# Two layers of a decoder in one block: merged instruction streams, state-space kernel products later, memory at fixed places

## The chip, the cores and the metric

The kernel runs on one core of one Trainium2 chip. The metric is the device time of one launch in microseconds (us). The kernel is written by hand, engine by engine: TensorE (PE) multiplies, VectorE (DVE), ScalarE (ACT) and GpSimd (POOL) compute, SyncE (SP) starts most transfers. Engines meet only by semaphores and at the end of each block.

## The reference, cut to what matters

Six layers act on `x` of shape (2, 512, 128); each ends with `x = layernorm(x + layer(x))`. Two of them are touched:

- **Layer 1**, linear attention: q, k, v = x @ w_attn, 16 heads of 8, q and k through elu+1; causal sums of k v and of k; `y = num / den`, then `@ w_proj`.
- **Layer 2**, cross attention with a state-space filter. Scores of each token against 77 context rows in 4 heads; the 32 largest of each row are kept (`top_k`) and go through a softmax; the mean over heads weights the context values to `c_t`. From `c_t @ W_film_in` and `W_film_out` come scales and shifts. Then

```
x = layernorm(x_text, g_norm_in, b_norm_in)
x = x * (1.0 + mod_gate * scale_in) + mod_gate * shift_in
y = s4d(x, log_dt, A_re, A_im, C_re, C_im, D_skip)
y = y * (1.0 + mod_gate * scale_out) + mod_gate * shift_out
xt = x_text + y
h = layernorm(xt, g_ffn, b_ffn)
xt = xt + gelu(h @ W1 + b1) @ W2 + b2
return layernorm(xt, g_norm_out, b_norm_out)
```

`s4d` is a causal convolution of length 512 per channel, done by a cosine and sine transform, a product with the transformed filter (the kernel K) and the transform back. K depends on the weights alone: `K = 2 Re sum_n dC_n exp(dtA_n * l)`, for 64 modes and 512 lags. Layers 3 to 6 (two mixtures of experts, gated attention, cross attention) are as they were.

## The kernel before

The 1024 tokens are 8 groups (`g`) of 128, four groups to each half (`b`, one of the two batches). `program` (at the end of the file) calls one function per layer. Each function opens a block of its own; at its end all engines meet, and then the next block starts.

**Layer 1**, `linear_attention` (L343 to L675). PE's order is written out in `order()`: features of half 0 and 1, then score, gather and project for each group. DVE masks, divides and adds in the same rhythm. Filter work is strewn in by `StateSpaceKernel`: ACT makes the angles of the near and far waves, their sines and the sizes (exponentials); DVE takes fractions at g = 1, 2, 4, 5; POOL multiplies the near wave with weights and sizes in `near_product` (L843). After the last group DVE runs `far_product` twice (L863) and then the layernorms of both halves (`Norm.dve`, L185). `Norm.dve` hands its variance to ACT and waits for the root (`Norm.act`, L214).

**Layer 2**, `cross_attention_ssm` (L901). DVE: a setup (wide keys, masks, constants from a bank), `norm_in(0)`, then for each group `select(g)`, the choice of the 32 largest by 32 small instructions, and `invert(g)`, the reciprocal of the sum. Between a choice and its `invert` stand three steps on other engines: POOL `shift(g)`, ACT `exp(g)`, POOL `weigh(g)`; after `invert`, POOL `average(g)` makes the mean over heads. The DVE loop always runs `select(g + 1)` ahead of `invert(g)`. `norm_in(1)` stands after g = 3, `film_of(0)` after g = 4, `multiply(0)` at g = 7. PE runs all scores first, then the filter's taps (`StateSpaceKernel.multiply`), their transform (`kernel_re`, `kernel_im`), and then this list:

```
order = [("mean", 0), ("film", 0), ("forth", 0), ("mean", 1), ("back", 0), ("film", 1), ("back_end", 0),
         ("forth", 1), ("up", 0), ("back", 1), ("back_end", 1), ("down", 0), ("up", 1), ("down", 1)]
```

`forth` and `back` are the transforms of a half (64 multiplications each; `back` and `back_end` are the two parts of the way back). `film_of` makes four banks of scales and shifts, `up_of` and `down` are the two matrices of the feed-forward part. A `Ring` gives each result a PSUM bank by a list of banks; PE must wait in `claim` until the bank's last use is drained. The banks of `mean`, `film` and `forth` of half 0 are 7, 0, 1, 2 in turn.

**Loads.** SP sends all that `send` has put on `core.to_load`. The wave tables (`load_waves`, four of 1 MB) go out at the start of the block of layer 2.

Of the kernel before, what the change touches and what calls it, by code (L numbers as in the profile page):

```python
# [9 lines left out]
U8 = mybir.dt.uint8  # L10
# [95 lines left out]
class Core:  # L106
# [33 lines left out]

    def issue_loads(self, sp):
# [10 lines left out]


# [73 lines left out]
KEPT = ("ident", "rows", "cols", "head_of", "ctxT")  # L227
CROSS = ("ca_wk", "ca_wv", "ca_wq", "ca_wo")


def load_all(core, x):
# [16 lines left out]
             ("xa", "mask_text", None, U8, None)]  # L248

    plan += [("ea", "sim", None, F32, None),  # L250
             ("ea", "causal_bias", None, F32, None),
             ("ea", "w_qkv", None, F32, None),
             ("ea", "w_o", [P, NE // 2, P], F32, io["w_o"].rearrange("(j e) d c -> (e d) j c", e=2))]
    for name in CROSS:
        core.resident(name, list(io[name].shape))
    for place in (core.ctx, core.experts, core.early):
        if place is core.experts:
            core.w_high, core.w_low = (core.tile(f"w_qkv_{n}", [P, NE // 2, 3 * HD], F32R, place) for n in ("high", "low"))
            core.ident16, core.bias16 = (core.tile(n, [P, P], BF16, place) for n in ("ident16", "bias16"))
            core.size = core.tile("x_size", [P, NT + NE], F32, place)  # L260
            core.gates = core.nc.dram_tensor("ea_gates", [NE, B, T], F32, kind="Internal").ap()
            core.rounded, core.w_split = core.sem("ea_operands_rounded"), core.sem("ea_weights_split")
        for group, name, *rest in plan:
            own = core.ctx if name in KEPT else core.experts if group == "ea" else core.early
            if group != "x" and own is place:
                shape, dt, _ = rest
                core.resident(name, shape or list(io[name].shape), dt, place)
    for name in ("taps", "kernel_re", "kernel_im"):
        core.resident(name, [P, LT, P], F32, core.early)
    core.resident("far", [P, P, LA], F32, core.early)  # L270
    core.resident("near", [P, P, LB], F32, core.early)
    send(core, [p if p[0] == "x" else (p[0], whole(core.tiles[p[1]]), io[p[1]] if p[4] is None else p[4])
                for p in plan])
    core.to_load_first = [p for p in core.to_load if p[0] == "ssk"]
    core.to_load = [p for p in core.to_load if p[0] != "ssk"]


def load_waves(core):

    plan = []  # L280
    for group, names in (("kernel_dft", ("cos_lag", "sin_lag")), ("dft", ("cos_half", "sin_half"))):
        for name in names:
            core.resident(name, [P, LT, T], F32, core.early)
            plan.append((group, core.tiles[name][:, :, :], core.io[name].rearrange("(l p) f -> p l f", p=P)))
    send(core, plan)
# [13 lines left out]
def load_gated(core):  # L299
# [8 lines left out]
    send(core, plan)  # L308


def load_last(core):
# [16 lines left out]
    send(core, plan)  # L328


def send(core, plan):

    counts = {}
    for group, _, _ in plan:
        counts[group] = counts.get(group, 0) + 16
    for group, n in counts.items():
        core.loaded[group] = (core.sem(f"{group}_loaded"), n)
    core.to_load += plan
# [4 lines left out]
def linear_attention(core, x, out):  # L343

    nc = core.nc
# [4 lines left out]
    with ExitStack() as ctx:  # L350
        def sb(name, shape, dt=F32):
            return core.tile("lin_" + name, shape, dt, ctx)

        def sem(name):
            return ctx.enter_context(nc.semaphore("lin_" + name))

        w_attn, w_proj = core.tiles["w_attn"], core.tiles["lin_w_proj"]
        ident, causal = core.tiles["ident"], core.tiles["causal"]
        head_of = core.tiles["head_of"]
        xT = sb("xT", [P, NT, P])  # L360
        qT = sb("qT", [P, NT, P])
        kT = sb("kT", [P, NT, P])
        k_rows = sb("k_rows", [P, NT, P])
        v_pad = sb("v_pad", [P, NT, STRIPS, SH * DIAG])
        one_pad = sb("one_pad", [P, SH * DIAG])
        ones = sb("ones", [P, P])
        tiny = sb("tiny", [1, P])
        strip_head = sb("strip_head", [P, SH])
        same_head = sb("same_head", [P, 2, P])
        exp_of = sb("exp_of", [P, 2, 512])  # L370
        relu_of = sb("relu_of", [P, 2, 512])
        q_strip = sb("q_strip", [P, 2, SH, P])
        scores = sb("scores", [P, 2, STRIPS, SH, P])
        state = sb("state", [P, 2, 2, P])
        den = sb("den", [P, 2, P])
        yT = sb("yT", [P, 2, P])
        res = sb("res", [P, NT, P])

        features = []
        for b in range(B):  # L380
            lo, hi = HT * b, HT * b + HT
            features += [(f"q{b}", qT[:, lo:hi], P), (f"k{b}", kT[:, lo:hi], P),
# [31 lines left out]
        def strip(r):  # L414
            return slice(SW * r, SW * r + SW)
# [3090 lines left out]
```

## Time and profile before

| | |
|---|---|
| device time, three runs | 641.32 us median (638.82 to 647.11) |
| span of the profiled execution | 647.5 us, first to last instruction |
| mean granted TensorE clock | 0.858 of full speed |
| busy share of the span | PE 73%, DVE 68%, ACT 41%, POOL 35% |

The profiled execution is one execution; its span is the only time of its own that is given, and it stands 6.2 us (1.0%) above the median of the three timed runs. A line of a timeline says: start in us, length in us, engine, line of the kernel, operation, result and operands, count, and in brackets how long the engine had been idle and what released it.

### The profile page before, as it was taken

To read this page: it belongs to the slowest core of one execution; us is meant where nothing else is said; L and a number is where in the kernel's file an instruction comes from. 1 tells how busy PE (TensorE), PEld (TensorE's weight loads), DVE (VectorE), ACT (ScalarE), POOL (GpSimd) and SP (SyncE) were. 2 spreads that over 40 slices of the span, in tenths; PEclk is the share of its full clock that TensorE was granted. 3 is DMA by queue.
4 is the path that set the end of the run, shared out by engine and by line. 5 is a ranking of instruction groups with operands and counts; after the bars stand their busy time and mean duration, and the time that the engine had idled before them with its cause. 6 is when DMAs were issued, how large, how long until landed. Compare 5 with 4: busy or idle time off the path is not lost. (4 is left out here: it accounts for less than half of the span.)

```text
span 647.5 us, 11995 instructions
## 1 busy us (share of the span) xinstructions
PE 470.4 (73%) x4136; PEld 361.4 (56%) x4136; DVE 442.5 (68%) x1480; ACT 268.0 (41%) x657; POOL 226.7 (35%) x265
## 2 busy tenths in 40 slices
PE   4698326484599776987776568978679888699980
PEld 2365213363477455766663457766367744398870
DVE  4879678999654677656385779995478547156626
ACT  5699612120013433654113636652256422265621
POOL 3231931445632002656000423140274136335530
PEclk9989857586799787999896896988979979799966
DMA  8100024100000022570000000000374101511121
GB/s 274 58 3 1 1 74 187 34 2 2 0 1 1 1 66 63 110 155 2 1 0 2 1 1 2 3 1 1 141 305 112 26 1 44 140 47 37 41 92 33
DMA packets 27966, 33.38 MB, mean 52 GB/s; under 512 B 4945, under 2 KB 21057, under 8 KB 27394
## 3 DMA queue, kind: packets, MB, share of 16 engines
q1 hardware_dynamic: 25970, 29.13, 15.3%
q0 software_dynamic: 1504, 3.15, 1.4%
q8 instruction: 34, 0.56, 0.4%
q10 hardware_dynamic: 432, 0.33, 0.2%
q14 instruction: 26, 0.21, 0.1%
HBM read 26.44 MB, written 6.16 MB: 50 GB/s over the span
## 5 line engine op out<-in xcount | busy, mean ns | idle before, releaser
L1789 POOL TENSOR_TENSOR ea_scaled_rows<-ea_scaled_rows 128x768 f32<-128x768 f32 (+2 forms) x24 | 27.7, 1156 | 62.1 <-ACT ea_scaled_rows L1716 60.9
L3209 POOL DMA_INDIRECT em_results<-em_y_slot,slot_rows x31 | 29.6, 956 | 37.1 <-DVE em_y_slot L3336 31.1
L219 ACT ACTIVATE norm_log<-norm_var 128x4 f32<-128x4 f32 x20 | 4.1, 205 | 86.4 <-DVE norm_var L197 86.4
L3080 PE MATMUL banks<-em_slotT,em_weights 128*128 128x128 f32 x248 | 36.0, 290 | 4.6 <-ACT em_weights L2972 2.8
L3080 PEld LDWEIGHTS banks<-em_slotT,em_weights 128*128 128x128 f32 x248 | 32.2, 202 | 6.9 <-issue 6.9
L1716 ACT ACTIVATE ea_scaled_rows<-banks,ea_gate 128x192 f32<-128x192 f32 x64 | 23.4, 418 | 25.0 <-PE banks L38 25.0
L2360 POOL TENSOR_TENSOR ga_to_end<-ga_cum 128x512 f32<-128x512 f32 x8 | 8.8, 1094 | 62.9 <-DVE ga_to_mid L2422 62.9
L3327 DVE SCALAR_TENSOR_TENSOR em_innerT<-banks,em_bias_of,em_soft 128x128 f32<-128x128 f32 x62 | 18.7, 343 | 15.5 <-ACT em_soft L3151 13.6
L3151 ACT ACTIVATE em_soft<-banks,em_bias_of 128x128 f32<-128x128 f32 x62 | 19.4, 366 | 17.6 <-PE banks L3080 13.1
L577 POOL TENSOR_TENSOR lin_q_strip<-lin_qT,lin_strip_head 128x512 f32<-128x512 f32 x8 | 12.2, 1525 | 35.0 <-PE banks L458 25.3
L2747 POOL TENSOR_TENSOR ca_prob<-ca_prob,ca_most 128x1232 f32<-128x1232 f32 x8 | 18.0, 2248 | 17.6 <-DVE ca_most L2800 17.6
L1672 PE MATMUL banks<-w_o,ea_mixed 128*128 128x128 f32 x128 | 17.7, 297 | 5.7 <-DVE ea_mixed L1910 5.7
L2151 PE MATMUL banks<-ga_q_mid,ga_k_mid 64*128 64x128 f32 x128 | 13.0, 359 | 11.8 <-DVE ga_k_mid L2432 6.7
L3092 PE MATMUL banks<-em_down,em_innerT 128*128 x124 | 19.4, 280 | 2.8 <-DVE em_innerT L3327 2.3
L1219 POOL TENSOR_TENSOR xa_prob<-xa_score,xa_top 128x308 f32<-128x308 f32 x8 | 5.6, 703 | 44.0 <-DVE xa_left L1316 44.0
L3204 POOL DMA_INDIRECT em_slots<-em_sent,em_where x16 | 15.6, 975 | 13.9 <-DVE em_where L3278 9.4
L1316 DVE MATCH_REPLACE8 xa_left<-xa_top,xa_left 128x77 f32<-128x77 f32 x96 | 20.3, 224 | 0.0
L1672 PEld LDWEIGHTS banks<-w_o,ea_mixed 128*128 128x128 f32 x128 | 16.3, 207 | 6.8 <-issue 3.8
L1877 DVE SCALAR_TENSOR_TENSOR ea_acc<-banks,ea_gate,ea_acc 128x192 f32<-128x192 f32 x24 | 10.0, 417 | 13.4 <-PE banks L38 13.2
L2151 PEld LDWEIGHTS banks<-ga_q_mid,ga_k_mid 64*128 64x128 f32 x128 | 11.2, 256 | 13.0 <-issue 11.6
L3092 PEld LDWEIGHTS banks<-em_down,em_innerT 128*128 128x128 f32 x124 | 16.2, 191 | 3.9 <-issue 3.6
L2659 PE MATMUL banks<-ident,ca_prob 128*77 128x128 f32 x128 | 17.7, 293 | 1.0 <-ACT ca_prob L2711 0.7
(505 smaller groups left out, 1526.0 us busy)
## 6 DMA issues: line engine op xcount, KB each, us to landing
em_up<-in_em_up SPq DMA_DIRECT2D x3, 1536.0 KB, 11.7
ea_wide<-ea_gates SPq DMA_DIRECT2D x4, 1024.0 KB, 16.5
em_down<-in_em_down SPq DMA_DIRECT2D x3, 768.0 KB, 13.1
em_slots<-slot_rows SPq DMA_DIRECT2D x1, 2108.0 KB, 10.8
w_qkv<-in_w_qkv SPq DMA_DIRECT2D x1, 1536.0 KB, 7.5
slot_rows<-em_slots SPq DMA_DIRECT2D x1, 1360.0 KB, 9.4
cos_lag<-in_cos_lag SPq DMA_DIRECT2D x1, 1024.0 KB, 5.6
sin_lag<-in_sin_lag SPq DMA_DIRECT2D x1, 1024.0 KB, 8.0
```

The source lines that it names most:

```text
L1316: ins = dve.match_replace(left[:, k, hh], top[:, k, r, hh], src[:, k, hh], SELECTED)
L1672: ins = pe.matmul(o.ps[:, i * P:(i + 1) * P], mixed[:, n % NX, i], t["w_o"][:, j], start=(j == 0 and i == 0), stop=(j == PAIRS - 1), skip_ ...
L1716: ins = act.activation(scaled_rows[:, g % 2, j - 1 + n], s.ps[:, n * QKV:(n + 1) * QKV], ACT.Copy, scale=gate[:, g, e:e + 1])
L1789: step(pool.tensor_tensor(scaled_rows[:, k, 0:n], scaled_rows[:, k, 0:n], scaled_rows[:, k, n:2 * n], ALU.add))
L2151: pe.matmul(both[n].ps[:, p * P:(p + 1) * P], k_mid[own(n), k, p], q_mid[own(n), k, p], start=True, stop=True, skip_group_check=True)
L2659: ins = pe.transpose(s.ps[0:G, i * P:(i + 1) * P], p[:, 4 * n + i], ident[:, :])
L2747: pool.tensor_tensor(p, p, spread(most[:, g % AHEAD], 2, [P, H, G]), ALU.subtract).then_inc(shifted, 1)
L3080: ins = pe.matmul(s.ps[:, k * P:(k + 1) * P], weights[:, n % NW, k // 2, k % 2 * P:(k % 2 + 1) * P], slotT[:, n], start=True, stop=True, s ...
L3092: ins = pe.matmul(s.ps[:, 0:P], innerT[:, n % NW, j], down_all[:, bass.ds(e, 1), j, :], start=(j == 0), stop=(j == 1))
L3151: act.activation(soft[:, n % NW, j], s.ps[:, j * P:(j + 1) * P], ACT.Silu, bias=bias_of[:, j, n:n + 1]).then_inc(soft_ready, 1)
L3209: pool.indirect_dma_start(core.results[:, :], bass.IndirectOffsetOnAxis(ap=slot_rows[:, s, P:P + 1].bitcast(U32), axis=0), y_slot[:, s % N ...
L3327: dve.scalar_tensor_tensor(innerT[:, n % NW, j], s.ps[:, HE + j * P:HE + (j + 1) * P], bias_of[:, 2 + j, n:n + 1], soft[:, n % NW, j], ALU ...
```

## The change

One function, `first_layers`, opens one block for layers 1 and 2. The two layer functions now return small pieces (one per stage and engine), and `first_layers` lists them engine by engine.

- **DVE.** Layernorm of half 0 of layer 1 stands inside the loop of layer 1, after g = 5; half 1's after the loop. `far_product` follows `norm_in(0)`. `invert(3)` stands ahead of `select(4)`, `invert(7)` right after `invert(6)`. `multiply(0)` and `combine(0)` stand ahead of `select(7)`, and `modulate(0)` and the layernorm behind it ahead of `film(1)`.
- **ACT.** The first layernorm root stands ahead of the sines; the second between the two halves of the far sizes.
- **PE.** Scores, filter work and transforms are mixed; `back(0)` is in one piece ahead of `mean(1)`, `up(0)` ahead of `forth(1)`, `down(0)` ahead of `back(1)`.
- **POOL.** `near_product` as before; `scale(0)` and `skip(0)` at g = 4; `shift(4)` behind `average(3)`; the pieces `bias` behind `skip(1)`.
- **SP.** `cos_half` and `sin_half` go out with the first loads, `w_qkv` and `w_o` no longer; `cos_lag`, `sin_lag` when `near_done` is 4, `w_qkv` and `w_o` after `far_done` and after the taps have been turned.
- **Banks.** Scores use banks 0 to 5; taps, columns, mean, film of half 0 and the transformed filter use 6 and 7 in turn.
- **Memory.** Tiles of both layers lie at fixed offsets in two rooms (`Region`); wave tables and expert weights take the places of the filter's waves. `xT` and `qT` have one half instead of two; `hT` and `x_bias` have tiles of their own.

```diff
-        order = [("mean", 0), ("film", 0), ("forth", 0), ("mean", 1), ("back", 0), ("film", 1), ("back_end", 0),
-                 ("forth", 1), ("up", 0), ("back", 1), ("back_end", 1), ("down", 0), ("up", 1), ("down", 1)]
-        for stage, b in order[:3]:
-            plan += work[b][stage]
-        ring.update(core.ring.plan(plan, (7, 0, 1, 2)))
+    order = [("mean", 0), ("film", 0), ("forth", 0), ("back", 0), ("mean", 1), ("film", 1), ("up", 0), ("forth", 1),
+             ("down", 0), ("back", 1), ("up", 1), ("down", 1)]
+    plan = ["taps", "norm_cols", "b1"]
+    for stage, b in order[:2]:
+        plan += work[b][stage]
+    plan += ["kernel_re", "kernel_im"]
+    ring.update(core.ring.plan(plan, (6, 7)))
...
+def first_layers(core, x, mid, out):
...
+    with nc.Block() as block:
+        @block.sync
+        def _(sp):
+            core.issue_loads(sp)
+            sp.wait_ge(kernel.near_done, 4)
+            for group, dst, src in core.waves_to_load:
+                sp.dma_start(dst, src).then_inc(core.loaded[group][0], 16)
+            ssm["sync"](sp)
+            sp.wait_ge(kernel.far_done, 2)
+            for group, dst, src in core.experts_to_load:
+                sp.dma_start(dst, src).then_inc(core.loaded[group][0], 16)
+        @block.tensor
...
+            two["consts"]()
+            two["queries"](0)
+            for g in range(HT):
+                two["score"](g)
+            two["queries"](1)
+            two["taps"]()
+            two["columns"]()
+            two["score"](4)
+            two["mean"](0)
+            two["film"](0)
+            two["score"](5)
+            two["kernel"]()
+            two["score"](6)
+            two["forth"](0)
+            two["score"](7)
+            two["back"](0)
+            two["mean"](1)
+            two["film"](1)
+            two["up"](0)
+            two["forth"](1)
+            two["down"](0)
+            two["back"](1)
+            two["up"](1)
+            two["down"](1)
+            two["busy"]()
+        @block.scalar
...
+            kernel.near_sizes_of(act)
+            core.norm.act(act, step)
+            kernel.load_waves(act)
+            for which in ("near", "far"):
+                for n in range(2):
+                    kernel.sine(act, which, n)
+            load_exp_and_log(act)
+            kernel.far_sizes_of(act, range(0, LA // 2))
+            core.norm.act(act, step)
+            kernel.far_sizes_of(act, range(LA // 2, LA))
+            core.norm.act(act, step)
+            two["values"]()
+            two["queries"](0)
+            two["exp"](0)
+            two["queries"](1)
+            two["exp"](1)
+            two["taps"]()
+            two["columns"]()
+            two["exp"](2)
+            two["exp"](3)
+            two["context"](0)
+            core.norm.act(act, step)
+            two["exp"](4)
+            two["kernel"]()
+            two["exp"](5)
+            two["exp"](6)
+            two["round"]()
+            two["exp"](7)
+            core.norm.act(act, step)
+            two["context"](1)
+            two["turned"](0)
+            two["gelu"](0)
...
+        @block.gpsimd
...
+            for g in range(NT):
+                two["weigh"](g)
+                if g == HT:
+                    two["scale"](0)
+                    two["skip"](0)
+                if g + 1 < NT and g + 1 != HT:
+                    two["shift"](g + 1)
+                two["average"](g)
+                if g + 1 == HT:
+                    two["shift"](HT)
...
+        @block.vector
...
+                if g == 5:
+                    one["norm"](0)
+            one["add"](NT - 1)
+            one["norm"](1)
+            two["setup"]()
+            two["norm_in"](0)
+            for n in range(2):
+                kernel.far_product(dve, n)
+            two["select"](0)
+            two["select"](1)
+            two["invert"](0)
+            two["select"](2)
+            two["invert"](1)
+            two["select"](3)
+            two["invert"](2)
+            two["b1"]()
+            two["invert"](3)
+            two["select"](4)
+            two["norm_in"](1)
+            two["film"](0)
+            two["select"](5)
+            two["invert"](4)
+            two["select"](6)
+            two["invert"](5)
+            two["multiply"](0)
+            two["combine"](0)
+            two["select"](7)
+            two["invert"](6)
+            two["invert"](7)
+            two["modulate"](0)
+            two["norm_ff"](0)
+            two["film"](1)
+            two["scale"](1)
+            two["multiply"](1)
+            two["combine"](1)
+            two["modulate"](1)
+            two["norm_ff"](1)
+            two["finish"](0)
+            two["finish"](1)
```

## Rows read from the trace of the kernel before

**Rows 1.** Busy time by stretch: length, then PE, PEld, DVE, ACT, POOL, clock, DMA
```profile
71.90:103.86 31.96, 8.32 (x17) 4.21 (x18) 21.24 (x63) 7.92 (x29) 14.62 (x9) 0.55 0.32 119
103.86:171.67 67.81, 38.41 (x433) 30.18 (x432) 64.67 (x443) 8.64 (x19) 35.08 (x49) 0.75 0.06 15
171.67:195.82 24.15, 20.61 (x139) 17.67 (x139) 12.82 (x28) 3.53 (x9) 8.54 (x8) 0.88 0.00 1
195.82:236.55 40.73, 33.12 (x168) 22.20 (x168) 25.14 (x98) 13.53 (x24) 4.81 (x4) 0.92 0.00 1
```

**Rows 2.** Timeline of DVE, end of layer 1 to the first choice
```profile
65.08 2.28 DVE L613 TENSOR_TENSOR lin_scores<-banks,causal 128x2048 f32<-128x2048 f32 x1
...
71.72 0.29 DVE L638 TENSOR_TENSOR lin_res<-banks,x 128x128 f32<-128x128 f32 x1 [0.39 <-PE banks L498]
76.11 5.79 DVE L867 TENSOR_TENSOR far<-ssk_far_angle,far 128x2048 f32<-128x2048 f32 x2 [4.10 <-ACT far L792]
...
83.13 1.14 DVE L197 TENSOR_SCALAR norm_var<-norm_mean_var 128x4 f32<-128x4 f32 x1
...
85.52 1.18 DVE L200 SCALAR_TENSOR_TENSOR norm_square<-norm_square,norm_var 128x4 f32<-128x4 f32 x1
...
87.96 0.86 DVE L192 BATCH_NORM_STATS2 norm_stats<-lin_res 128x6 f32<-128x128 f32 x4
...
90.54 1.11 DVE L203 TENSOR_SCALAR x<-lin_res,norm_mean_var,norm_root 128x128 f32<-128x128 f32 x4
92.25 0.17 DVE L1409 MEMSET xa_ones<- 1x128 f32 x1 [0.60 <-PEq L423]
...
96.86 0.87 DVE L192 BATCH_NORM_STATS2 norm_stats<-x 128x6 f32<-128x128 f32 x4
...
103.86 0.48 DVE L1305 TENSOR_TENSOR xa_score<-banks,xa_mask_bias 128x308 f32<-128x308 f32 x1 [1.85 <-PE banks L1024]
```

**Rows 3.** Timeline of ACT, end of layer 1
```profile
58.80 1.28 ACT L739 ACT_TABLE_LOAD   x1
...
68.72 7.25 ACT L792 ACTIVATE far<-ssk_zr 128x128 f32<-128x128 f32 x32
```

**Rows 4.** Near product on POOL: ns min/median/max of one, first and last start
```profile
L853 POOL TENSOR_TENSOR ssk_near_wave<-ssk_near_wave,ssk_small x8: 1050/1054/1602, 63.9 to 71.6; 128x512 f32<-128x512 f32 x8
L861 POOL TENSOR_TENSOR near<-ssk_near_wave,near x4: 1255/1256/3191, 79.8 to 85.4; 128x512 f32<-128x512 f32 x4
```

**Rows 5.** Timelines of DVE and POOL after the choice of group 3
```profile
129.95 0.46 DVE L1329 TENSOR_REDUCE xa_total<-xa_prob 128x4 f32<-128x308 f32 x1
...
133.62 0.83 POOL L1227 TENSOR_TENSOR xa_prob<-xa_left,xa_prob 128x308 f32<-128x308 f32 x1
```

**Rows 6.** Timelines of PE and ACT: scores, filter transform, film, feed-forward
```profile
109.17 2.34 PE L1024 MATMUL banks<-xa_k_wide,xa_qT 128*128 128x308 f32 x8 [0.68 <-ACT xa_qT L1148]
...
130.02 5.16 PE L1050 MATMUL banks<-taps,cos_lag 128*128 128x128 f32 x32 [2.56 <-issue]
135.01 3.74 PE L1050 MATMUL banks<-taps,sin_lag 128*128 128x128 f32 x32
...
142.38 5.40 PE L1072 MATMUL banks<-xa_wfilm,xa_cT 128*128 128x512 f32 x8 [0.68 <-ACT xa_cT L1148]
...
197.29 3.70 PE L1120 MATMUL banks<-xa_xT,xa_w_scaled 128*128 128x512 f32 x8 [0.67 <-ACT xa_xT L1148]
...
139.97 0.56 ACT L1148 COPY xa_meanT<-banks 77x512 f32<-77x512 f32 x1
```

**Rows 7.** Timeline of DVE, behind the choices
```profile
150.63 2.72 DVE L1338 SCALAR_TENSOR_TENSOR xa_film<-banks,rows,xa_film_const 128x512 f32<-128x512 f32 x4
...
170.81 0.47 DVE L1329 TENSOR_REDUCE xa_total<-xa_prob 128x4 f32<-128x308 f32 x1 [1.17 <-POOL xa_prob L1227]
...
182.32 3.26 DVE L1338 SCALAR_TENSOR_TENSOR xa_film<-banks,rows,xa_film_const 128x512 f32<-128x512 f32 x4 [8.86 <-PE banks L1072]
...
208.24 0.69 DVE L1380 TENSOR_TENSOR xa_xt<-banks,xa_xt 128x512 f32<-128x512 f32 x1 [8.73 <-issue]
```

More of the change, by code:

```diff
@@ L268, in load_all @@
[L268 to L272, printed above, removed]
-                for p in plan])
[L274 to L285, printed above, removed]
+    core.ident16, core.bias16 = (core.tile(n, [P, P], BF16) for n in ("ident16", "bias16"))
@@ new lines, in load_all @@
+    core.first = Region(core, core.first_at, core.first_at + FIRST_ROOM)
+    for group, name, shape, dt, _ in named:
+        if name not in KEPT:
+            core.first.resident(name, shape or list(io[name].shape), dt)
+    core.first.resident("far", [P, P, LA])
+    core.first.resident("near", [P, P, LB])
+    plan = send(core, [p if p[0] == "x" else (p[0], whole(core.tiles[p[1]]), io[p[1]] if p[4] is None else p[4])
+                for p in plan])
+    core.to_load_first = [p for p in plan if p[0] == "ssk"]
@@ L863, in far_product @@
     def far_product(self, dve, n):
-        dve.wait_ge(self.sines["far"], n + 1)
-        dve.wait_ge(self.far_sizes, LA)
+        dve.wait_ge(self.sines, self.turn_of("far", n))
+        dve.wait_ge(self.sizes, LB + LA)
         far = self.far[:, self.half(n)]
@@ new lines, in cross_attention_ssm, with half, filmed @@
+    w1_ready = sem("w1_ready")
+    carried_ready = sem("carried_ready")
+    normed = sem("normed")
+    u_ready = sem("u_ready")
+    x_bias_ready = sem("x_bias_ready")
+    skip_ready = sem("skip_ready")
+    part_ready, y_ready = sem("part_ready"), sem("y_ready")
+    biased = sem("biased")
+    xt_ready = sem("xt_ready")
+    h_ready = sem("h_ready")
+    def half(b):
+        return slice(HT * b, HT * b + HT)
+    def filmed(eng, b):
+        for g in range(HT * b, HT * b + HT):
+            ring[f"film{g}"].taken(eng)
@@ new lines, in back @@
+        def back(b):
+            s = ring[f"y{b}"]
+            pe.wait_ge(y_ready, 2 * b + 2)
+            s.claim(pe)
+            for l in range(LT):
+                for f in range(LT):
+                    for w, src, first in ((t["cos_half"], yr, True), (t["sin_half"], yi, False)):
+                        ins = pe.matmul(s.ps[:, l * P:(l + 1) * P], w[:, f, l * P:(l + 1) * P], src[:, f],
+                                        start=(f == 0 and first), stop=(f == LT - 1 and not first),
+                                        skip_group_check=True)
+            ins.then_inc(s.filled, 1)
@@ new lines, in down @@
+        def down(b):
+            s = ring[f"down{b}"]
+            s.claim(pe)
+            for j in range(4):
+                ring[f"up{b}{j}"].taken(pe)
+            for i in range(HT):
+                for j in range(4):
+                    ins = pe.matmul(s.ps[:, i * P:(i + 1) * P], up[:, j, HT * b + i], t["xa_w2"][:, j],
+                                    start=(j == 0), stop=(j == 3), skip_group_check=True)
+            ins.then_inc(s.filled, 1)
+        return {"consts": consts, "queries": queries, "score": score, "taps": lambda: core.kernel.multiply(pe, ring["taps"]),
+                "columns": columns_of, "kernel": kernel_of, "mean": mean_of, "film": film_of, "forth": forth,
+                "back": back, "up": up_of, "down": down, "busy": lambda: keep_busy(pe, x, 8)}
```

1613 lines of the change are left out of this document (777 added, 836 removed).

## The prediction

> **What bounds the kernel now.** I read the timeline of DVE first, then those of ACT, POOL and PE beside it, and last the table by stretch. Up to 64.8 us the two kernels issue the same work in the same order on every engine. Behind 236.6 us, where layer 3 starts, nothing is changed either. So the change is worth what it does between these points. The table cuts that stretch by what DVE does [rows 1]. Between the end of layer 1's loop and the first choice DVE is busy 21 of 32 us. In the eight choices it is busy 64.7 of 67.8 us: DVE alone is the bound there. From the last `invert` to `multiply(1)` it is busy 12.8 of 24 us, waiting 8.9 us for the film of half 1 [rows 7]. In the rest it is busy 25 of 41 us, and waits 8.7 us for the way back of half 1 [rows 7]. PE is at 0.55 and 0.75 of its clock in the first two stretches [rows 1]. A merged block can save waits in stretches 1, 3 and 4; in stretch 2 there is hardly one to save, and each wait that the new order puts there is paid in full.
>
> **Stretch 1, to the first choice (before: starts at 103.86).** I follow the new order with the old durations.
> - DVE puts half 0's layernorm ahead of the last carry and mask; the mask started at 65.08, the short carry at 64.75. A layernorm alone takes 87.96 to 91.65, 3.7 us [rows 2]. The loop's end moves from 72.0 to 75.7.
> - ACT was through with the near sizes at 58.80 and loaded the sine table at once [rows 3]. Now the root stands first, and its variance comes only at 64.75 + 1.45 = 66.2. So ACT idles 7.4 us and issues the root till 66.7. Two table loads and four sines take 68.72 − 58.80 = 9.9 us [rows 3], half the far sizes 3.6: 80.2. The second root comes at 80.7. The variance of half 1 is there at 77.2; DVE stands 3.5 us. With 1.7 us of root polishing and scaling DVE is at 82.5.
> - The barrier's 0.6 us and the wait for PE's constants go [rows 2]: 1.3 of the 4.6 us between 92.25 and 96.86 was that wait; the rest with the memset moved leaves 2.5 us: 85.0. `norm_in(0)` takes 96.86 to 102.0 (103.86 less its wait of 1.85), 5.2 us: 90.2. The far products took 5.8 us beside POOL [rows 2]; at 2.3 us each, the length of the mask of the same 2048 columns at 65.08, 4.6 us: 94.8. They cover the wait of 1.85 us for the first scores [rows 2]. The second half of the far sizes ends at 84.4 and is hidden.
> - POOL's near product now starts with the sines' end near 71.7 instead of 63.95. It took 22.7 us (63.95 to 85.4 + 1.3) [rows 4], so it reaches to about 92. Formerly DVE met it in one layernorm, where a `tensor_scalar` on four columns took 1.14 and one `scalar_tensor_tensor` 1.18 us instead of 0.17 [rows 2]: up to 1.0 us lost each. Now it lies beside half 1's layernorm and the setup: eight DVE instructions that work from SBUF alone (three of the polish, the first scaling, four casts and scalings of the masks). Bounds: nothing, and 8 × 1.0. I take 6.0, three quarters of the upper end, since POOL is never idle there and the two rows both show nearly the whole wait. First choice: 100.8, a **gain of 3.1** (9.1 without the port, 1.1 with all of it).
>
> The Trainium skill, "SBUF — State Buffer", section "Who interferes with whom", says that a VectorE instruction with two SBUF inputs, or in a two-port mode, and a GpSimd one that reads SBUF exclude each other for a whole instruction. The two stretched rows agree; by the rule taken at its full length the first choice would come at 102.8 and the sum below would be 2 us more.
>
> **Stretch 2, the choices (before 67.8 us).** Four additions.
> - `invert(3)` ahead of `select(4)`. The choice of group 3 ended at 129.9 and POOL's weighing, which `invert(3)` needs, at 133.62 + 0.83 = 134.45 [rows 5]; before, a whole choice of 6 us stood ahead of `invert(3)` and hid this. Now DVE is free 1.0 us after the choice and waits to 4.6: **+3.6**.
> - Film of half 0. With banks 6 and 7 in turn, the third film needs the first drained by DVE, the fourth the second. One film costs PE 1.35 us at the lower clock [rows 6], DVE 0.68 [rows 7]. DVE begins film 0, PE starts film 2 at 0.7 and film 3 at 2.1, DVE is done at 4.2 instead of 2.7: **+1.5**. `score(5)` stands behind it: **+0.3**.
> - `score(6)` stands behind the filter's transform, and that behind the fourth film. `select(5)` and `invert(4)` take 6.9 us. PE needs 5.16 + 3.74 for the transform and 0.6 for a score [rows 6], 9.5 us: **+2.6**. Then `forth(0)` (2 × 3.74) against `select(6)` and `invert(5)` (6.9): **+0.5**. `combine(0)` moves here: **+1.4**, paid back in stretch 3.
> - `invert(7)` behind `invert(6)`. POOL must shift, average and weigh after the last choice, as in the first item: DVE waits 3.5 us instead of 1.2 [rows 7]: **+2.3**.
> Together **+12.2**.
>
> **Stretch 3 (before 24.15 us).** After the last `invert`: `modulate(0)` 2.1, to its variance 1.5, root 0.5, and 0.5 for POOL's `average(7)` beside it. ACT takes `context(1)` only now, at 4.6. Mean to film took 139.97 to 142.38, 2.4: 7.0. Four films at the lower clock 5.4, `up(0)` with transposes and a copy 1.3 + 3.7, `forth(1)` 7.5 [rows 6]: 24.9. **+0.8**. The way back of half 0 and the combine have left this stretch, but ACT's order, the cold films and `up(0)` ahead of `forth(1)` use up what they leave.
>
> **Stretch 4 (before 40.73 us).** `multiply(1)` and `combine(1)` 3.7, the way back 7.4, its start no longer behind `up(0)`; formerly 208.24 − 195.82 = 12.4. **−1.3**. The 28.3 us after it are the same list.
>
> **Loads and memory.** First loads swap 2 MB for 2 MB behind what layer 1 needs; the lag tables leave at about 92 and are wanted behind 140; the expert weights land during the choices. Cover is tens of us each: nothing. Fixed offsets change no instruction: nothing. ACT's three rounding copies go between `exp(6)` and `exp(7)`, where it idles: nothing.
>
> **Sum** −3.1 + 12.2 + 0.8 − 1.3 = +8.6 us. On the profiled execution 647.5 becomes 656.1 of span; that execution lies 6.2 us above the median, and nothing in the sum scales with that, so the time is 641.3 + 8.6 = **650 us**, slower by 1.3%.
>
> **The rivals.**
> - *The port costs nothing.* Stretch 1 gains 9.1: +2.6, 644 us. For it: of the layernorm beside the near product, stats and aggregates kept their length. Against: both stretched rows.
> - *The clock comes up.* Choices with PE work among them keep PE at its upper level: the transform loses 1.4, the films 0.9 and 1.7, the feed-forward of half 1 about 2. With a small port cost this gives −1 to +2: 640 to 643 us. For: more PE work at stretch 2. Against: 0.75 there before with as much [rows 1], and pauses before each piece remain.
> - *Faster over all.* POOL, released from DVE by the waits, and the earlier start let the choices run as tightly as before: stretch 2 grows by `combine(0)` alone, 1.4. Then −9.1 + 1.4 + 0.8 − 1.3 = −8, 633 us. For: only that the choices were 95% busy before. Against: [rows 5], where POOL's chain took 4.5 us with nothing in its way.
> - *Slower by over 2%.* Between the fourth film and `score(6)` PE does not leave the lower level. The transform takes about 15 us instead of 8.9 (two levels, a factor of 2 on 3.74) and `forth(0)` as much: +6.1 for `score(6)`, +7 for `multiply(0)`: +22, 663 us. It decides from the point where the second 32 multiplications of the transform take over 5 us. Against: they took 3.74 directly behind a first group of 5.16 [rows 6]. For: a choice of 6 us lies before and after.
> - *It does nothing.* Gains and new waits cancel within 1 us. That is covered by the second rival's range.
>
> **How the numbers follow.** Forecast (645 to 656) 0.53, port free 0.15, clock up 0.13, faster over all 0.09, low clock 0.10. The range 637 to 658 leaves out the low clock and most of the fast case. Within 2% (628.5 to 654.1), about what a measurement of this kernel can tell from no change, lie the forecast but for its upper fifth, and three rivals: 0.76. Slower by more: 0.10 of the low clock and 0.08 of the forecast, 0.18. Faster by more: the tail of the fast case, 0.06.
>
> **What would show it.** First choice (the add of the masks to scores of group 0) at 99 to 103 us; short DVE instructions of about 1.2 us between 80 and 92. A DVE wait of some 3.5 us for POOL's weighed rows ahead of `invert(3)` and `invert(7)`, one of 2 to 3 us for PE ahead of `select(6)`, one of about 10 us ahead of `multiply(1)`. ACT idle 58.8 to 66.2. Layer 3 starts at about 245. Wrong would be: no wait ahead of `select(6)`, or the first choice before 96, or a difference behind layer 3's start of more than 2 us.

## The result, and the profile after

The changed kernel takes **651.61 us** (median of 4 runs, 650.84 to 652.57); the kernel before, run beside it, 640.76 us. The ratio is **1.0138**, with a 95% interval of 1.0081 to 1.0195: slower by 1.4%. The forecast was 650 us, 1.3% slower. The profiled execution of the new kernel has a span of 649.8 us at a mean granted clock of 0.829.

The same four stretches as in [rows 1], of the changed kernel: length, then busy time of PE, its weight loads, DVE, ACT and POOL, the clock and the DMA share.

```profile
78.32:101.74 23.42, 8.36 (x20) 4.24 (x19) 21.73 (x46) 8.32 (x36) 12.30 (x11) 0.53 0.26 90
101.74:181.83 80.09, 48.88 (x492) 37.33 (x491) 67.14 (x446) 10.70 (x24) 35.69 (x49) 0.69 0.12 34
181.83:206.69 24.86, 18.99 (x90) 12.25 (x91) 9.63 (x27) 7.04 (x11) 11.25 (x11) 0.86 0.00 1
206.69:245.90 39.21, 28.82 (x156) 20.04 (x154) 25.16 (x97) 7.95 (x17) 1.09 (x1) 0.87 0.00 1
```

The choices (second row) have 2.5 us more work on DVE than before and 12.3 us more length: DVE was busy 95% of this stretch and is now 84%. Nearly all of the change's loss stands in this row.

**Stretch 1.** DVE's timeline, from the layernorm inside layer 1's loop to the first choice, answers to [rows 2]:

```profile
66.76 0.17 DVE L221 TENSOR_SCALAR norm_var<-norm_mean_var 128x4 f32<-128x4 f32 x1
...
68.04 1.11 DVE L227 TENSOR_SCALAR x<-x,norm_mean_var,norm_root 128x128 f32<-128x128 f32 x4
...
76.17 0.96 DVE L619 RECIPROCAL lin_den<-banks 128x128 f32<-128x128 f32 x1 [3.10 <-PE banks L505]
...
79.68 1.10 DVE L221 TENSOR_SCALAR norm_var<-norm_mean_var 128x4 f32<-128x4 f32 x1
81.40 0.72 DVE L223 TENSOR_TENSOR norm_square<-norm_root 128x4 f32<-128x4 f32 x1 [0.63 <-ACT norm_root L244]
82.15 1.20 DVE L224 SCALAR_TENSOR_TENSOR norm_square<-norm_square,norm_var 128x4 f32<-128x4 f32 x1
83.38 1.19 DVE L225 SCALAR_TENSOR_TENSOR norm_root<-norm_square,norm_root 128x4 f32<-128x4 f32 x1
84.61 5.03 DVE L227 TENSOR_SCALAR x<-x,norm_mean_var,norm_root 128x128 f32<-128x128 f32 x4
...
101.74 0.47 DVE L1237 TENSOR_TENSOR xa_score<-banks,xa_mask_bias 128x308 f32<-128x308 f32 x1
```

The same layernorm stands here twice. At 66.76, with POOL idle, the variance, a step of the polish and the four scalings take 0.17, 0.16 and 1.11 us. At 79.68, beside POOL, the variance takes 1.10, the three steps of the polish 0.72, 1.20 and 1.19, and the four scalings together 5.03 us. The rest to read: a wait of 3.10 us for PE at 76.17 that was 1.10 before.

ACT and POOL in that stretch, answers to [rows 3, 4]:

```profile
66.97 0.21 ACT L243 ACTIVATE norm_log<-norm_var 128x4 f32<-128x4 f32 x1 [8.45 <-DVE norm_var L221]
...
68.72 3.71 ACT L751 ACTIVATE ssk_near_wave<-ssk_near_wave 128x2048 f32<-128x2048 f32 x2
...
81.17 0.20 ACT L244 ACTIVATE norm_root<-norm_log 128x4 f32<-128x4 f32 x1
```

```profile
72.58 8.17 POOL L822 TENSOR_TENSOR ssk_near_wave<-ssk_near_wave,ssk_small 128x512 f32<-128x512 f32 x8 [18.91 <-ACT ssk_near_wave L751]
80.83 4.95 POOL L826 TENSOR_TENSOR ssk_near_wave<-ssk_near_wave,ssk_near_wave 128x512 f32<-128x512 f32 x4
85.86 4.92 POOL L830 TENSOR_TENSOR near<-ssk_near_wave,near 128x512 f32<-128x512 f32 x4
```

ACT stands idle 8.45 us for the variance, and so POOL's product lies from 72.58 to 90.8, over the whole second layernorm.

**The choices.** The DVE rows with a wait, answers to [rows 5, 7]:

```profile
132.30 0.47 DVE L1261 TENSOR_REDUCE xa_total<-xa_prob 128x4 f32<-128x308 f32 x1 [3.54 <-POOL xa_prob L1173]
...
147.74 0.75 DVE L1270 SCALAR_TENSOR_TENSOR xa_film<-banks,rows,xa_film_const 128x512 f32<-128x512 f32 x1 [1.51 <-PE banks L1038]
149.44 0.75 DVE L1270 SCALAR_TENSOR_TENSOR xa_film<-banks,rows,xa_film_const 128x512 f32<-128x512 f32 x1 [0.95 <-PE banks L1038]
150.47 0.48 DVE L1237 TENSOR_TENSOR xa_score<-banks,xa_mask_bias 128x308 f32<-128x308 f32 x1 [0.28 <-PE banks L990]
...
158.74 0.48 DVE L1237 TENSOR_TENSOR xa_score<-banks,xa_mask_bias 128x308 f32<-128x308 f32 x1 [1.23 <-PE banks L990]
...
165.98 0.69 DVE L1295 TENSOR_TENSOR xa_part<-banks,kernel_re 128x512 f32<-128x512 f32 x1 [0.21 <-PE banks L1050]
...
180.97 0.47 DVE L1261 TENSOR_REDUCE xa_total<-xa_prob 128x4 f32<-128x308 f32 x1 [3.61 <-POOL xa_prob L1173]
```

Two of 3.5 to 3.6 us for POOL's weighed rows ahead of `invert(3)` and `invert(7)`, three short ones for the film and the score behind it, 1.23 for `score(6)`, 0.21 for `forth(0)`. The four drains of the film, 2.72 us in [rows 7], take 5.36 from 144.83 to 150.19. PE at the third and fourth film and behind them, an answer to [rows 6]:

```profile
145.62 3.78 PE L1038 MATMUL banks<-xa_wfilm,xa_cT 128*128 128x512 f32 x4 [2.90 <-DVE xa_film L1270]
149.20 1.24 PE L990 MATMUL banks<-xa_k_wide,xa_qT 128*128 128x308 f32 x2
150.22 4.38 PE L1016 MATMUL banks<-taps,cos_lag 128*128 128x128 f32 x32
154.44 3.74 PE L1016 MATMUL banks<-taps,sin_lag 128*128 128x128 f32 x32
...
189.41 5.23 PE L1038 MATMUL banks<-xa_wfilm,xa_cT 128*128 128x512 f32 x8 [0.67 <-ACT xa_cT L1103]
```

PE waited 2.90 us for DVE to drain the first bank. Then it worked without a pause, and the transform's first half took 4.38 us, not the 5.16 of [rows 6], which followed a pause. The last row, the film of half 1, comes back below.

**Behind the choices.** DVE's waits, answers to [rows 7]:

```profile
191.52 0.75 DVE L1270 SCALAR_TENSOR_TENSOR xa_film<-banks,rows,xa_film_const 128x512 f32<-128x512 f32 x1 [3.66 <-PE banks L1038]
...
206.69 0.69 DVE L1295 TENSOR_TENSOR xa_part<-banks,kernel_re 128x512 f32<-128x512 f32 x1 [9.61 <-PE banks L1050]
...
217.93 0.69 DVE L1312 TENSOR_TENSOR xa_xt<-banks,xa_xt 128x512 f32<-128x512 f32 x1 [7.56 <-issue]
...
234.04 0.16 DVE L223 TENSOR_TENSOR norm_square<-norm_root 128x4 f32<-128x4 f32 x1 [2.91 <-ACT norm_root L244]
...
246.55 0.17 DVE L1935 MEMSET ea_ones<- 128x128 f32 x1 [0.67 <-PEq L1397]
```

### The profile page after: what moved, and what is told of

Same layout as the page of the kernel before. It is cut to its first block and busy times, and to the rows that moved or that the text cites. A ratio compares the mean times of both kernels' runs of the same rounds, so it can differ in the third digit from the quotient of the medians.

```text
span 649.8 us, 11987 instructions
## 1 busy us (share of the span) xinstructions
PE 480.1 (74%) x4136; PEld 365.1 (56%) x4136; DVE 446.3 (69%) x1480; ACT 268.4 (41%) x656; POOL 222.0 (34%) x265
## 5 line engine op out<-in xcount | busy, mean ns | idle before, releaser
L568 POOL TENSOR_TENSOR lin_q_strip<-lin_qT,lin_strip_head 128x512 f32<-128x512 f32 x8 | 12.2, 1527 | 35.7 <-PE banks L474 26.8
L981 PE MATMUL banks<-xa_xT,xa_wq 128*128 128x512 f32 x4 | 4.1, 1140 | 21.0 <-ACT xa_xT L1103 21.0
L1114 ACT ACTIVATE xa_prob<-xa_prob 128x308 f32<-128x308 f32 x8 | 3.7, 456 | 38.7 <-POOL xa_prob L1165 38.7
L190 PE MATMUL banks<-x,ident 128*128 128x512 f32 x40 | 18.0, 597 | 1.2 <-DVE xa_xt L1328 0.8
```

The costliest lines, as they stand in the source:

```text
L190: ins = pe.matmul(s.ps[:, :], self.core.tiles["ident"][:, :], x[:, 0:HT], start=True, stop=True)
```

## The experiments

All are made from the changed kernel but for the first. Three lengths are read from each profile, since the code before and behind them is the same in all: **A**, from the start of DVE's first residual add in layer 1 to the first choice; **B**, from the first choice to the first DVE instruction of layer 3; and the **choices**, the first part of B, up to the end of the last `invert`. The first add itself starts anywhere from 40.5 to 43.2 us by execution; how steady they are is said below the table. "Time" is the median of the timed runs, with the ratio to the kernel before on the same chip and its 95% interval; before itself had medians of 641.25, 641.71 and 643.49 us on the three chips of the experiments.

| kernel | first add | A | B | choices | A + B | time | ratio |
|---|---|---|---|---|---|---|---|
| before, first profile | 41.81 | 62.05 | 133.29 | 67.81 | 195.3 | 640.76 | |
| before, second profile | 42.92 | 62.07 | 132.80 | 68.53 | 194.9 | 640.52 | |
| changed | 42.51 | 59.23 | 144.81 | 80.09 | 204.0 | 651.61 | 1.0138 (1.0081 to 1.0195) |
| invert(3) later | 43.19 | 59.23 | 142.25 | 77.73 | 201.5 | 649.97 | 1.0109 (1.0015 to 1.0203) |
| film banks | 41.91 | 59.25 | 142.86 | 76.32 | 202.1 | 642.57 | 1.0022 (0.9974 to 1.0069) |
| scores earlier | 42.55 | 59.24 | 144.82 | 78.58 | 204.1 | 651.21 | 1.0131 (1.0047 to 1.0215) |
| thin near product | 41.62 | 52.32 | 146.60 | 79.66 | 198.9 | 641.49 | 0.9997 (0.9955 to 1.0040) |
| layernorms behind loop | 42.72 | 56.33 | 144.98 | 80.18 | 201.3 | 646.21 | 1.0054 (1.0010 to 1.0099) |
| half 1's film | 40.50 | 59.22 | 139.99 | 78.86 | 199.2 | 644.74 | 1.0039 (0.9998 to 1.0080) |
| all but the thin one | 41.71 | 56.34 | 142.34 | 76.95 | 198.7 | 642.41 | 1.0013 (0.9969 to 1.0057) |
| and root ahead of context(0) | 42.90 | 56.34 | 141.21 | 76.29 | 197.6 | 643.31 | 0.9981 (0.9942 to 1.0020) |
| the same, scores late again | 40.63 | 56.05 | 141.46 | 76.61 | 197.5 | 643.45 | 1.0004 (0.9966 to 1.0041) |

A is 59.22 to 59.25 in the five kernels that share its code. So A can be read to some tenths of a us. B cannot. The thin product and the layernorms behind the loop leave all code behind the first choice as it is, and their B are 146.60 and 144.98 beside 144.81; the same choices took 78.86 to 80.18 us in four kernels, and 67.81 and 68.53 in the two profiles of before. A difference in B under 2 us from one profile of each is therefore not clear of noise.

The medians of whole runs say yet another thing. With the film banks A + B is 1.9 us less than in the changed kernel, the median 9.0 less. Its profile is one of three runs of 648.9 to 650.0 us; the other seven took 640.9 to 644.0, and no profile shows one of them. All four runs of the changed kernel took 650.8 to 652.6. Where those other 7 us lie is open. So the mechanisms are judged by A, B and the waits, the worth of a version by the ratio, and the two are not added.

### A second profile of the kernel before

The kernel before, unchanged.

> The kernel before once more, for a second profile. Theory A (the change is worth what it does ahead of layer 3, the rest varies by itself): layer 3 starts on DVE at 237.1 us as in the first profile, within 0.5, and the stretch from there to the end is shorter than the 410.4 us of the first profile, about 402 to 404, as in the changed kernel (403.2). Rival B (the changed kernel also speeds up layers 3 to 6, through addresses or loads): the rest takes about 410 again.

Its span was 638.7 us. A and B agree with the first profile to 0.02 and 0.5 us. Layer 3 began at 237.79 and what follows took 400.9 us; in the first profile it took 410.4 (647.5 − 237.15). Theory A holds in the main: the first profile was slow behind layer 3, in code that the change does not touch; layer 3 itself came 0.64 us later than in the first profile, a little outside the 0.5 expected. The 9.5 us between the two profiles arise from 309 to 386 us behind the start of layer 3, all in layer 6: the first profile has waits there that it calls remote, among them 12.3 us of ACT for `em_silu` and 6.1 of DVE for `em_y_slot`, and the second has none. What made them is open. Against the second profile the changed kernel loses 246.55 − 237.79 = 8.8 us up to layer 3 and (649.8 − 246.55) − 400.9 = 2.4 us behind it, 11.1 together.

### invert(3) behind the next choice

```diff
-            two["invert"](3)
             two["select"](4)
+            two["invert"](3)
```

> The changed kernel with select(4) ahead of invert(3) again. Theory A (each wait of DVE among the choices is paid in full): the wait of 3.5 us for POOL's weighed rows goes, the means of half 0 come later but are still ready for the film; layer 3 starts 3.5 us earlier, at 243.0. Rival B (PE and POOL bound the later choices): the wait returns ahead of the film or of score(6), and layer 3 starts within 1 us of 246.5.

B fell by 2.56 us, between the two expectations. The wait of 3.54 went, and the waits for film fell to one of 0.56, but a new wait came:

```profile
142.38 0.16 DVE L223 TENSOR_TENSOR norm_square<-norm_root 128x4 f32<-128x4 f32 x1 [4.62 <-ACT norm_root L244]
```

```profile
138.66 0.58 ACT L1103 COPY xa_meanT<-banks 77x512 f32<-77x512 f32 x1 [8.87 <-PE banks L1025]
141.43 0.58 ACT L1103 COPY xa_cT<-banks 128x512 f32<-128x512 f32 x1 [2.18 <-PE banks L1033]
141.91 0.21 ACT L243 ACTIVATE norm_log<-norm_var 128x4 f32<-128x4 f32 x1
```

The first fence is DVE, the second ACT. ACT has `context(0)` ahead of the root that DVE waits for; `context(0)` needs `average(3)`, which needs `invert(3)`. With `invert(3)` one choice later ACT is caught between two PE results when the variance comes. The early `invert(3)` costs what was forecast, 3.54, but it also buys something: an early film.

### Film of half 0 in banks of its own

```diff
+    ring.update(core.ring.plan(["film0", "film1", "film2", "film3"], (3, 4, 7, 6)))
```

The edit is cut to the line that changes a bank: films 0 and 1 go from banks 7 and 6 to 3 and 4, which are free of scores by then, so that no film waits for the drain of another.

> The changed kernel with the first two films of half 0 in banks 3 and 4, so that no film waits for DVE. Theory A: the film's waits of 1.5 and 0.95 us go; the transform of the filter starts some 5 us earlier, so the 1.2 us ahead of select(6) goes too, and 0.5 ahead of select(5) and multiply(0); in all 3.5 to 4 us, layer 3 at 242.5 to 243. Rival B: only the film's own 1.5 to 2.5 us are won.

The choices fell by 3.77 us, far more than the 1.5 us put on the banks; B fell by 1.95. The four drains stand together again, without a wait inside:

```profile
144.25 2.72 DVE L1269 SCALAR_TENSOR_TENSOR xa_film<-banks,rows,xa_film_const 128x512 f32<-128x512 f32 x4
146.89 0.47 DVE L1236 TENSOR_TENSOR xa_score<-banks,xa_mask_bias 128x308 f32<-128x308 f32 x1
```

The wait ahead of `score(6)` was 0.49 instead of 1.23. So up to the last `invert` theory A holds, with its 3.5 to 4 us. Behind it 1.8 us are lost again, in code that is unchanged. PE's eight multiplications for the film of half 1:

```profile
185.06 6.44 PE L1037 MATMUL banks<-xa_wfilm,xa_cT 128*128 128x512 f32 x8 [0.68 <-ACT xa_cT L1102]
```

They took 5.23 us in the changed kernel, at a granted clock of 0.70; here it was 0.57. That is 1.2 of the 1.8 us. DVE's wait for the root of half 0's last layernorm, 3.52 instead of 2.91, is the other 0.6. The gain in B falls in the range of rival B, but not by its cause.

### Scores 6 and 7 ahead of the filter's transform

```diff
-            two["kernel"]()
             two["score"](6)
-            two["forth"](0)
             two["score"](7)
+            two["kernel"]()
+            two["forth"](0)
```

> The changed kernel with score(6) and score(7) ahead of the transform of the filter on PE. Theory A: the wait ahead of select(6) (1.2 us) goes, but forth(0) starts no earlier, so multiply(0) waits for it: of the 1.2 us at most 0.2 to 0.5 is left, layer 3 at 246.0 to 246.5. Rival B: all of 1.2 is won, layer 3 at 245.3.

B did not move (144.82 for 144.81). The wait for `score(6)` went, and `multiply(0)` waited 1.32 us for PE instead of 0.21, as theory A had it. Even so the choices became 1.51 us shorter: `multiply(0)` started 0.88 us earlier, and one instruction of `combine(0)` took 0.7 instead of 1.3. Behind the choices all of it was lost as with the banks: the film of half 1 took PE 6.25 us at a granted clock of 0.59, and the wait for the root was 3.42.

### A thin near product

Each of the four parts of the near product has one column of lags instead of 32; the rest of the near wave is left out, and the taps are not the reference's.

```diff
-        parts = [slice(32 * j, 32 * j + 32) for j in range(4)]
-        shape = [P, 32, LB]
+        parts = [slice(32 * j, 32 * j + 1) for j in range(4)]
+        shape = [P, 1, LB]
```

> The changed kernel with POOL's near product done for one channel in each 32 (16 instructions as before, 1/32 of the size), the rest of the product is left out: the filter is not the reference's. Theory A (the shared port costs 6 to 7 us ahead of the first choice): the first choice comes at 95 to 96 instead of 101.7, layer 3 at about 240, time about 6 us less than the changed kernel. Rival B (the stretched instructions hide in the wait for ACT): the first choice comes at 100 or later.

A fell by 6.91 us. POOL was through in 3.1 us instead of 18.2, and the layernorm that had been stretched was not:

```profile
78.42 0.17 DVE L221 TENSOR_SCALAR norm_var<-norm_mean_var 128x4 f32<-128x4 f32 x1
80.45 0.16 DVE L223 TENSOR_TENSOR norm_square<-norm_root 128x4 f32<-128x4 f32 x1 [1.86 <-ACT norm_root L244]
80.65 0.16 DVE L224 SCALAR_TENSOR_TENSOR norm_square<-norm_square,norm_var 128x4 f32<-128x4 f32 x1
80.85 0.16 DVE L225 SCALAR_TENSOR_TENSOR norm_root<-norm_square,norm_root 128x4 f32<-128x4 f32 x1
81.04 1.12 DVE L227 TENSOR_SCALAR x<-x,norm_mean_var,norm_root 128x128 f32<-128x128 f32 x4
```

The rows say what the stretch cost in the changed kernel: 0.93 + 0.56 + 1.04 + 1.03 + 3.9 and 0.3 for a cast is 7.8 us more on DVE; 1.2 of it would have been spent on the later root (the wait of 1.86 instead of 0.63), and PE's wait at the loop's end was 2.73 for 3.10 in this run; 7.8 − 1.2 + 0.4 = 7.0, beside the 6.91 measured. That POOL's work makes these instructions long is shown by this run, since nothing else was changed. B rose by 1.8, so that layer 3 came 5.1 us earlier, counted from the first add. The choices were not longer (79.66); the film of half 1 took 6.72 us at a granted clock of 0.55, and the root's wait was 3.65.

### Both layernorms of layer 1 behind the loop

```diff
-                if g == 5:
-                    one["norm"](0)
             one["add"](NT - 1)
+            one["norm"](0)
             one["norm"](1)
```

On ACT the first root stands behind the four sines and half of the far sizes, beside the second one.

> The changed kernel with both layernorms of layer 1 behind its loop and the first root of ACT behind the sines and half the far sizes. Theory A (the early root holds ACT 8.4 us idle ahead of the sines, and that pushes the near product into DVE's path): the sines start at 60 to 61, the near product ends near 83, the port is met for less long; the first choice comes 2 to 4 us earlier, at 98 to 100. Rival B (the layernorm inside the loop hides a wait of PE and pays for itself): the first choice comes at 101.7 or later.

A fell by 2.90 us. The loop ended at 72.91 instead of 78.32: the layernorm of 3.7 us is out of it, and the wait of 3.10 for PE is 1.10 again, with the granted clock from 66 to 72 us back at 1.00. POOL's product moved forward with the sines, but so did the first layernorm, and it was stretched just as the other had been:

```profile
78.63 5.03 DVE L227 TENSOR_SCALAR x<-x,norm_mean_var,norm_root 128x128 f32<-128x128 f32 x4
...
86.16 1.11 DVE L227 TENSOR_SCALAR x<-x,norm_mean_var,norm_root 128x128 f32<-128x128 f32 x4
```

### Film of half 1 earlier

ACT takes `context(1)` ahead of the root of the feed-forward's layernorm; PE takes `forth(1)` ahead of `up(0)` and `back(1)` ahead of `down(0)`.

```diff
-            core.norm.act(act, step)
             two["context"](1)
+            core.norm.act(act, step)
```

```diff
-            two["up"](0)
             two["forth"](1)
-            two["down"](0)
+            two["up"](0)
             two["back"](1)
+            two["down"](0)
```

> The changed kernel with context(1) ahead of the layernorm root on ACT, forth(1) ahead of up(0) and back(1) ahead of down(0) on PE. Theory A (ACT's order and up(0) stand in the way of half 1's transform): film of half 1 comes 1.3 us earlier, forth(1) 2.2 us more; multiply(1) at about 203.2 instead of 206.7; of this 0.5 to 1 is lost since back(1) waits for up(0); layer 3 at 243.5 to 244. Rival B (the wait turns into one ahead of the layernorm of half 0 or of down(0)): less than 1 us is won.

B fell by 4.8 us, the most of all edits of order. Of this 1.2 stands in the choices, which the edit does not touch; 3.6 stand behind them, where theory A had 2.5 to 3:

```profile
185.18 0.16 DVE L223 TENSOR_TENSOR norm_square<-norm_root 128x4 f32<-128x4 f32 x1 [2.80 <-ACT norm_root L244]
...
200.31 0.69 DVE L1295 TENSOR_TENSOR xa_part<-banks,kernel_re 128x512 f32<-128x512 f32 x1 [7.58 <-PE banks L1050]
```

Counted from the first add, `multiply(1)` starts at 159.8 instead of 164.2. Counted from the end of the choices it is 3.1 us earlier, for theory A's 3.5. DVE pays 2.3 us more for the root at once (2.80 for 0.51), and that is already taken off.

### All edits together, and two more orders

The first has all edits but the thin product. The second also has this; the third is the second with the scores behind the transform again.

```diff
-            two["context"](0)
             core.norm.act(act, step)
+            two["context"](0)
             two["exp"](4)
```

> All of it together: select(4) ahead of invert(3), films in banks 3, 4, 7, 6, scores ahead of the filter's transform, layernorms behind the loop, context(1), forth(1) and back(1) earlier. Theory A (the parts add up, 3.5 + 4 + 3 + 2.7): layer 3 at about 233 to 235, time 637 to 641, at or below the kernel before. Rival B (waits take each other's place): layer 3 not before 238, slower than the kernel before by 1 us or more.

> All edits together, and now ACT's root of half 1's input layernorm stands ahead of context(0), whose PE result it does not need. Theory A: the 4.62 us for which DVE waited for that root at 138.01 was a new wait made by ACT's order, so it goes: DVE's root wait falls under 1 us, but film of half 0 then waits some 1.5 us more for PE; layer 3 starts 2 to 4 us earlier, at 237 to 239, and the kernel stands within 1% of the one before. Rival B: the choices are held by PE's film and POOL's chain in any case, so that the wait only moves to film(0) (3 us or more there) and layer 3 starts at 240 as in the version without this edit.

> The same without the edit of the scores: score(6) and score(7) stand behind the filter's transform, as in the changed kernel. Alone that edit was worth 0.0 us. Theory A: with the other waits gone DVE reaches select(6) earlier and the wait for score(6) is 2 to 4 us instead of 1.23; layer 3 starts 1 to 3 us later than with the scores ahead. Rival B: PE idles less with the transform between the scores, multiply(0) comes earlier, and layer 3 starts at the same time or earlier.

The parts do not add up. Alone they took 2.56, 1.95, 0.0, 2.7 and 4.8 us off A + B, 12.0 in sum; together 5.4. The waits that the single edits removed came back in two places. On ACT, DVE stands 4.62 us for the root behind `context(0)` and 2.96 for the one behind `context(1)`. And `multiply(1)` still waits 9.19, since PE's work ahead of it takes longer:

```profile
181.44 6.43 PE L1037 MATMUL banks<-xa_wfilm,xa_cT 128*128 128x512 f32 x8 [0.67 <-ACT xa_cT L1102]
...
190.41 5.43 PE L1049 MATMUL banks<-xa_u,cos_half 128*128 128x128 f32 x32 [2.54 <-issue]
```

In the kernel with only half 1's film moved these took 5.43 and 3.81 us, 2.6 less; it needed 21.73 us from the last `invert` to `multiply(1)`, this one 24.50. With the root ahead of `context(0)` the wait of 4.62 fell to 0.51, and this came instead:

```profile
135.08 0.49 DVE L223 TENSOR_TENSOR norm_square<-norm_root 128x4 f32<-128x4 f32 x1 [0.51 <-ACT norm_root L244]
140.99 0.75 DVE L1269 SCALAR_TENSOR_TENSOR xa_film<-banks,rows,xa_film_const 128x512 f32<-128x512 f32 x1 [2.43 <-PE banks L1037]
...
182.30 0.16 DVE L223 TENSOR_TENSOR norm_square<-norm_root 128x4 f32<-128x4 f32 x1 [2.96 <-ACT norm_root L244]
```

B fell by 1.1 us of the 4.1 that the wait had lost: mostly rival B, and within what B varies by itself. The scores' order made 0.25 in B, nothing that can be told. All three versions are level with the kernel before (1.0013, 0.9981 and 1.0004, all intervals hold 1); none of those tried beats it.

## Why the prediction was right

The forecast was 8.6 us more than before. Up to layer 3 the changed kernel's profile stands 9.4 us behind the first profile of before and 8.8 behind the second; the rest of the 10.85 us between the medians cannot be placed with one profile of the changed kernel; the second profile of before, near its median, is 2.4 us shorter behind layer 3. By its steps:

| step | forecast | measured from the first profile | from the second |
|---|---|---|---|
| to the first choice | −3.1 | −2.1 from 103.86, −2.8 by A | −2.8 by A |
| choices | +12.2 | +12.3 | +11.6 |
| last `invert` to `multiply(1)` | +0.8 | +0.7 | +0.4 |
| `multiply(1)` to layer 3 | −1.3 | −1.5 | +0.1 |

So the agreement is good in the first three steps; in the last the two profiles of before differ by 1.6 us themselves.

**Stretch 1: right in sum, with two errors inside.** The port was the term of the widest bounds, 0 to 8, taken as 6.0; measured were 6.9 by the thin product, 6.6 by its rows. The step counted eight instructions that each lose up to 1.0 us. The variance and the three of the polish lost 0.6 to 1.0 each and one cast 0.3, and half of what was stretched, 3.9 of 7.8 us, fell on the four scalings of 128x128, counted as one. POOL's product took 18.2 us and not the 22.7 assumed, and the end at about 92 did not follow from 71.7 and 22.7 either; measured was 90.8. Unforeseen was that the layernorm in the loop also makes PE late: `gather` of the last group cannot start before DVE has masked it, the granted clock from 66 to 72 us fell to 0.80 from 1.00, and DVE waits 3.10 instead of 1.10 us. With the layernorms behind the loop both came back. The second root, forecast at 3.5 us of standing, was 0.63, because the variance came at 80.8 instead of 77.2, when ACT was nearly ready for it. The two errors, +2.0 and −2.9 us, and the port's +0.6 to +0.9 nearly cancel, and that is luck.

**The choices: the right items, three of them wrong in size.** `invert(3)` 3.54 for 3.6; the banks 2.6 for 1.5; `score(5)` 0.28 for 0.3; `score(6)` 1.23 for 2.6; `forth(0)` 0.21 for 0.5; `combine(0)` 2.0 for 1.4; `invert(7)` 2.4 more for 2.3. The sum is 12.3 for 12.2, because the errors cancel. The banks were too cheap since 1.35 us for one film was the mean of a row of 5.40 for four, at a granted clock of 0.68, a mean of both levels; here two films took 3.78 at 0.50, the lower level. The row of 5.16 us for the transform followed a pause of PE; in the new order it comes out of work and takes 4.38. The waits are right as prices of what stands in the trace, but not as gains: taking the first away brought 2.56, not 3.54.

**The rivals.** *Port free* is out by the thin product. *Clock up* is out: the choices got 0.69, less than the 0.75 and 0.80 of before. *Faster over all* is out by the two waits of 3.5 us, *slower by over 2%* by the second half of the transform at 3.74 us, under its deciding point of 5.

**The clause that would have made it wrong.** A difference of more than 2 us behind layer 3 was named as such. There is one: −7.1 us against the first profile of before and +2.4 against the second. So by its own words the clause is met, whichever profile is taken. The −7.1 belongs to the slow end of the first profile and not to the change. The forecast laid that profile's 6.2 us above the median aside without asking where they lay; they lay behind layer 3, and laying them aside did no harm. The +2.4 is open: all profiles scatter from 397.5 to 403.3 us there, and one profile of each does not tell what the change may owe to the later layers.

## What to carry to other kernels

Before moving a small result earlier, ask which long chain stands behind the engine that has to make it: here ACT stood 8.45 us for one variance, and so pushed POOL's product onto the layernorm. Four PSUM results that another engine drains in a row should have four banks of their own if they are free (3.8 us within the choices here, of which 1.9 reached layer 3). A wait's length in the trace is not what removing it brings: 2.56 us came of one of 3.54. Look behind the stretch that was edited, too: what was gained in the choices was partly lost where PE's clock was lower. When several waits are removed together, other waits take much of it back: 12.0 us of single gains gave 5.4.

## What the runs showed of the hardware

**POOL stretches DVE instructions that follow one another.** Four scalings of 1.11 us together took 5.03 us beside POOL's product of 1.24 us per instruction (4.95 over 4): 1.26 us each, about one POOL instruction. The statistics and aggregates beside the same product kept 0.87 and 0.38. The rule of the Trainium skill, "SBUF — State Buffer", section "Who interferes with whom", is a lock between the two engines, held for a whole instruction, for VectorE instructions in a two-port mode or, against a GpSimd one that reads SBUF, with two SBUF inputs. The lengths agree with it; in which mode the scalings ran no run shows.

**The same multiplications take PE 3.70 to 6.72 us.** The eight for the film of half 1 took 3.70 us in the first profile of before, at a granted clock of 1.00; between a pause of 4.91 us and them PE had worked 6 us on the way back of half 0 and on the mean. In the changed orders that way back stands elsewhere, and behind pauses of 3.8 to 4.6 us and a mean of 2.05 us the eight took 5.23 us at 0.70, 6.25 at 0.59, 6.44 at 0.57 and 6.72 at 0.55. So a gain ahead of such a pause can be lost behind it, as 1.5 us were with the scores earlier.

**Unchanged code is granted different clocks.** A stretch of 34 us in layer 5, in the second profile of before, and then in the changed kernel (columns as in the table by stretch):

```profile
460.79:494.79 34.00, 25.75 (x317) 18.42 (x319) 23.79 (x38) 17.96 (x28) 18.47 (x18) 0.90 0.53 212
```

```profile
469.55:503.55 34.00, 27.59 (x305) 19.17 (x309) 22.27 (x30) 17.44 (x26) 18.30 (x17) 0.75 0.53 212
```

Each begins 223.0 us behind the start of layer 3. Ten of the twelve profiles show 0.90 here and two show 0.75, the changed kernel and the one with `invert(3)` later; what picks one or the other is open. All that lies behind layer 3's start took 397.5 to 403.3 us in eleven profiles, and 410.4 in one.

**Even layer 1 has an early and a late form.** The first residual add came between 40.50 and 43.19 us; with the clock of 26 to 38 us at 0.86 it came at 40.50 and 40.63, with 0.72 at 41.62 to 41.91, with 0.61 to 0.67 at 42.51 to 43.19. A difference of 2 us in the first choice between two profiles is no evidence until the add has been looked at.
